# Self attention of one core in a changed order: front part by halves, scores two tiles ahead, one score round of the cross attention one key tile later

## The chip, the cores and the metric

The kernel runs on one core of a Trainium2 chip. The metric is the time of one execution in device microseconds (us); the kernel before has a median of 2081.81 us. The core has five engines with queues of their own that run in order: TensorE (PE, whose weight loads the profile shows as PEld), VectorE (DVE), ScalarE (ACT), GpSimd (POOL) and SyncE (SP), which issues the transfers. They meet only at semaphores.

## What is computed

One layer on 1024 tokens of width 512 (16 batches of 64), with 16 heads of 32, in three parts.

```python
# cross attention: 1601 context tokens a batch, 257 image and 1344 text, own weights and own softmax each
k = rms_norm(linear(ctx_txt, k_w, k_b), norm_k_w);   v = linear(ctx_txt, v_w, v_b)
out = attention(q, k, v) + attention(q, k_img, v_img)
x = x + linear(out, o_w, o_b)
# self attention, 64 tokens a batch; BitLinear: ternary weights, activations rounded to 8 bits a token
sw = 1.0 / clip(mean(abs(w)), 1e-05);      wq = clip(round(w * sw), -1, 1) / sw
sx = 127.0 / clip(max(abs(x), axis=-1));   xq = clip(round(x * sx), -128, 127) / sx
x = x + bitlinear(attention(q, k, v), w_o)       # q, k, v = bitlinear(layernorm(x), w_*), causal mask
# feed forward with Walsh-Hadamard transforms, silu gate, 2048 hidden
```

The change touches the cross attention in one condition and rewrites the order of the self attention. Both kernels compute all of it.

## The kernel before

**Cross attention** (`build_cross`, 0 to 1607 us). Keys and values of each batch are made from the context in five units: units 0 to 2 of 384 columns, unit 3 of 192, and unit 4, the image, of 258. For each unit PE makes four key tiles (`keys`, L938 to L940, twelve products each) and two or three value tiles (`values`, L957 to L959). ACT copies each key tile out twice, as key (L526) and squared (L532); POOL adds the squares (L461, L469), and PE sums them over the partitions (`norms`, L970). Beside that runs the unit before: `previous` calls two rounds of scores (`scores`, L1066, eight heads each), which DVE takes out of PSUM, four products a round (L733). Round 0 stands ahead of the unit's key tiles, round 1 behind key tile 1 (behind key tile 2 in unit 0). In the image unit the rounds are those of the last text unit: after them DVE takes the maxima (`maxima`, L756), and ACT makes the exponent's bias (`negate`, L554) and the first of eight exponentials (`exp`, L566) between key tiles 2 and 3. `weigh` (L1090) multiplies the probabilities of the batch before with its values.

**Self attention** (`build_self`, 1609 to 1777 us) works on eight token tiles of 128. All orders are written out by hand, one list for each engine:

- PE: the output projection of the cross attention (L1520, eight tiles); the turn of the rounded tokens (`turn`, L1529); the row of token scales (L1536); 16 query and key products over 512 tokens each (L1547); eight value products (L1558); then attention, tile by tile. There PE has scores(0) to scores(2) (L1573), and for each t transposes(t) (L1584), scores(t + 3), outputs(t) (L1600). scores(t) waits until DVE has read scores(t - 1): there is one set of score banks, `s_ps`.
- DVE: output bias (L1430), residual and statistics (`residual`, L1419, L1423), normalisation (L97), maxima (`largest`, L1384), rounding (L1399), diagonals for the row of scales (L1442), the query and key products out of PSUM (L1454, L1457), values (L1462); `ternary(n)` (L1404, L1406) rounds weight n of four (query, key, value, output) in two passes. In attention: scores(t) (mask L1470, maxima L1475) and sums(t) (L1480, L1482).
- ACT: absolute sums of the weights, their scaling (L1330), scaling of the tokens (L1345), copies of turned tiles (L1336), then exp (L1357) and the copies of probabilities (L1364) and results (L1373).
- POOL: shift(t) (L1301) subtracts the maxima, divide(t) (L1307) multiplies with the reciprocal sums; then the tile can be transposed.

DVE's attention loop is

```python
scores(0)
for t in range(NT):
    if t + 1 < NT:
        scores(t + 1)
    sums(t)
```

and PE's, which the change leaves as it is,

```python
for t in range(3):
    scores(t)
for t in range(NT):
    transposes(t)
    if t + 3 < NT:
        scores(t + 3)
    outputs(t)
```

## Time and profile before

| | |
|---|---|
| median of 3 runs | 2081.81 us (2081.14 to 2081.86) |
| profiled execution, its own time | 2082.64 us |
| span of its instructions | 2080.6 us |
| PE busy, share of the span | 1986.0 us, 95% |
| DVE, ACT, POOL busy | 1043.7, 877.7, 785.8 us |
| mean granted TensorE clock | 0.97 |
| self attention, first to last PE instruction | 1609.5 to about 1777 us |

Matmuls overlap in their pipeline, so a PE that is busy all the time need not run at its best rate; idle time in front of an instruction and what ended it tell more. The clock column is 1.00 at 2.4 GHz and 0.50 at 1.2 GHz. In a timeline each row has its start, its duration, engine, line, operation, output and inputs, the count, and in brackets the engine's idle time before it with what ended it.

### The profile page before, as it was taken

What the parts mean: (1) busy time and instruction counts of PE and PEld (TensorE: products, weight loads), DVE (VectorE), ACT (ScalarE), POOL (GpSimd) and SP (SyncE); (2) the same over time, 40 slices, a digit from 0 to 9 for tenths busy, and PEclk for the clock granted to TensorE, in tenths of its full rate; (3) what the DMA queues carried; (4) which work ended last, traced back from release to release, by engine and by line L of the source; (5) the groups of instructions that cost most, each with busy time, mean ns of one, the idle gap of its engine ahead of it and who ended that gap; (6) DMA issues with size and microseconds to landing.
All of it is one profiled execution on the core that took longest, in us unless ns stands there. A gap on an engine that the chain in (4) does not pass through costs nothing. (4 is left out here: it accounts for less than half of the span.)

```text
span 2080.6 us, 48323 instructions
## 1 busy us (share of the span) xinstructions
PE 1986.0 (95%) x19784; PEld 1614.6 (78%) x19784; DVE 1043.7 (50%) x2401; ACT 877.7 (42%) x1553; POOL 785.8 (38%) x595
## 2 busy tenths in 40 slices
PE   6999999999999999999999999999998687799999
PEld 6778888888888888888888888888886346578887
DVE  3354546354545545454546354545554674554433
ACT  4253544445262526262544445262525415333222
POOL 3453444354344534452444344344531023132321
PEclk9999999999999999999999999999998775899999
DMA  4155656474747474656656474747473200122221
GB/s 165 35 185 174 189 159 215 146 227 155 230 141 213 151 234 148 207 161 198 183 167 208 153 227 149 236 134 211 149 223 114 83 1 2 59 100 99 81 71 41
DMA packets 207860, 313.57 MB, mean 151 GB/s; under 512 B 62396, under 2 KB 161144, under 8 KB 205208
## 3 DMA queue, kind: packets, MB, share of 16 engines
q1 hardware_dynamic: 206392, 308.35, 46.8%
q8 instruction: 156, 2.56, 0.5%
q10 hardware_dynamic: 1248, 2.14, 0.3%
q14 instruction: 64, 0.52, 0.1%
HBM read 201.73 MB, written 108.69 MB: 149 GB/s over the span
## 5 line engine op out<-in xcount | busy, mean ns | idle before, releaser
L526 ACT ACTIVATE b_kT<-b_kv,b_kbw,b_wqk 128x384 f32<-128x384 f32 (+2 forms) x320 | 198.1, 619 | 834.7 <-PE b_kv L940 830.9
L938 PE MATMUL b_kv<-b_hi,w_hi 128*128 128x384 f32 (+2 forms) x1280 | 417.1, 326 | 16.3 <-DVE w_lo L782 15.7
L940 PE MATMUL b_kv<-b_hi,w_lo 128*128 128x384 f32 (+2 forms) x1280 | 400.9, 313 | 0.5 <-issue 0.5
L939 PE MATMUL b_kv<-b_lo,w_hi 128*128 128x384 f32 (+2 forms) x1280 | 399.9, 312 | 0.0
L665 DVE COPY b_V<-b_kv 128x512 f32<-128x512 f32 (+1 forms) x208 | 143.8, 691 | 450.2 <-PE b_kv L959 450.2
L957 PE MATMUL b_kv<-w_hi,b_hi 128*128 128x512 f32 (+1 forms) x832 | 342.1, 411 | 0.0
L959 PE MATMUL b_kv<-w_hi,b_lo 128*128 128x512 f32 (+1 forms) x832 | 328.2, 394 | 0.0
L958 PE MATMUL b_kv<-w_lo,b_hi 128*128 128x512 f32 (+1 forms) x832 | 327.6, 394 | 0.0
L733 DVE CUSTOM_DVE_ANT_0 b_S<-b_s,b_rb 128x384 f32<-128x384 f32 (+1 forms) x600 | 259.9, 485 | 120.2 <-PE b_o L1090 68.1
L461 POOL TENSOR_TENSOR b_ssum<-b_sq 128x384 f32<-128x384 f32 (+2 forms) x80 | 70.4, 880 | 602.3 <-ACT b_sq L532 602.3
L938 PEld LDWEIGHTS b_kv<-b_hi,w_hi 128*128 128x128 f32 x1280 | 242.1, 189 | 66.2 <-issue 56.6
L566 ACT ACTIVATE b_S<-b_S,b_nm,b_rq 128x256 f32<-128x256 f32 (+2 forms) x256 | 266.0, 1042 | 1.0
L676 DVE STREAM_TRANSPOSE b_S<-b_S 128x1024 f32<-128x1024 f32 (+1 forms) x195 | 227.6, 1203 | 40.8 <-ACT b_S L566 40.8
L418 POOL TENSOR_TENSOR b_lo<-b_raw,b_hi 128x1536 fp32r<-128x1536 f32 (+2 forms) x80 | 236.3, 2954 | 29.4 <-ACT b_hi L541 29.4
L940 PEld LDWEIGHTS b_kv<-b_hi,w_lo 128*128 128x128 f32 x1280 | 242.2, 189 | 0.7 <-issue 0.7
L939 PEld LDWEIGHTS b_kv<-b_lo,w_hi 128*128 128x128 f32 x1280 | 242.7, 190 | 0.0
L959 PEld LDWEIGHTS b_kv<-w_hi,b_lo 128*128 128x128 f32 (+1 forms) x832 | 153.2, 184 | 37.9
L957 PEld LDWEIGHTS b_kv<-w_hi,b_hi 128*128 128x128 f32 (+1 forms) x832 | 153.9, 185 | 31.1 <-issue 3.5
L958 PEld LDWEIGHTS b_kv<-w_lo,b_hi 128*128 128x128 f32 (+1 forms) x832 | 154.0, 185 | 29.5 <-issue 1.9
L469 POOL TENSOR_TENSOR b_ssum<-b_ssum,b_sq 128x384 f32<-128x384 f32 (+2 forms) x160 | 140.2, 877 | 70.0 <-ACT b_sq L532 67.4
L532 ACT ACTIVATE b_sq<-b_kv,b_kb 128x384 f32<-128x384 f32 (+2 forms) x320 | 166.7, 521 | 0.0
L1798 POOL TENSOR_TENSOR f_wlo<-f_wraw,f_whi 128x1024 fp32r<-128x1024 f32 x30 | 72.1, 2403 | 194.0 <-ACT f_whi L1807 194.0
(204 smaller groups left out, 2757.8 us busy)
## 6 DMA issues: line engine op xcount, KB each, us to landing
b_S<-p_spill SPq DMA_DIRECT2D x750, 128.0 KB, 3.0
p_spill<-b_S SPq DMA_DIRECT2D x180, 512.0 KB, 3.4
b_raw<-in_ctx_txt SPq DMA_DIRECT2D x48, 768.0 KB, 5.2
f_wraw<-in_w_up_gate SPq DMA_DIRECT2D x32, 512.0 KB, 3.5
b_raw<-in_ctx_img SPq DMA_DIRECT2D x16, 516.0 KB, 5.3
b_spare<-in_q_w SPq DMA_DIRECT2D x7, 1024.0 KB, 7.7
b_raw<-in_ctx_txt SPq DMA_DIRECT2D x16, 384.0 KB, 4.5
p_spill<-b_S SPq DMA_DIRECT2D x15, 384.0 KB, 6.6
```

The source lines that it names most:

```text
L418: pool.tensor_tensor(lo[slot][:, 0:n], raw[:, 0:n], hi[slot][:, 0:n].bitcast(F32), ALU.subtract).then_inc(lo_done, 1)
L526: nc.scalar.activation(kT[:, oc, 0:n], k_ps[:, 0:n], ACT.Identity, bias=kbw[:, v, oc:oc + 1], scale=wqk[:, v, oc:oc + 1]).then_inc(k_done, 1)
L532: nc.scalar.activation(sq[:, oc % 2, 0:n], k_ps[:, 0:n], ACT.Square, bias=bias).then_inc(sq_done, 1)
L566: nc.scalar.activation(keys, keys, ACT.Exp, bias=nm[:, v, p:p + 1], scale=rq[:, 0, b:b + 1], accum_out=sums[:, v, p:p + 1]).then_inc(eimg_ ...
L676: dve.transpose(tile, tile).then_inc(turn_done, 1)
L733: dve.tensor_tensor_reduce(out=S[:, k0:k0 + keys, p, :], in0=s_ps[p % 4][:, at:UNIT_REAL[u]].rearrange("p (k n) -> p k n", n=BK), in1=rb[: ...
L938: pe.matmul(out, w_hi[:, w, c, o], h[:, c, :], start=c == 0, stop=False)
L939: pe.matmul(out, w_hi[:, w, c, o], l[:, c, :], start=False, stop=False)
L940: last = pe.matmul(out, w_lo[:, w, c, o], h[:, c, :], start=False, stop=c == C - 1)
L957: pe.matmul(out, h[:, c, k], w_hi[:, w, c, :], start=c == 0, stop=False)
L958: pe.matmul(out, h[:, c, k], w_lo[:, w, c, :], start=False, stop=False)
L959: last = pe.matmul(out, l[:, c, k], w_hi[:, w, c, :], start=False, stop=c == C - 1)
```

## The change

1. Cross attention: the second score round stands behind key tile 2 in all units (the third tile, counted from 0), where it stood behind key tile 1 in units 1 to 4. In unit 4 the second group of `weigh` goes with it.
2. Self attention, front part: tiles 0 to 3 and 4 to 7 go as two halves through normalisation, maxima, scaling, rounding, turn, row of scales, query and key products and value products. All products of a half alternate between the banks `c_o0` and `c_o1` (`ITEMS`, `emptied`). The query and key products of half 0 are taken out by DVE in turn with the normalisation and maxima of half 1.
3. The output bias is added by POOL (eight instructions), no longer by DVE; the output projection has six banks (`x1_ps`) where it had two.
4. The values are taken out of PSUM by ACT (`value`), no longer by DVE.
5. All four value products of a half stand ahead of the next half, and attention begins behind the last of all eight. DVE's attention loop is written one tile further ahead: scores(0), scores(1), ternary(3), then scores(t + 2) before sums(t).

```diff
@@ -1158,7 +1158,7 @@
                                 weigh(b - 1, t)
                         for oc in range(C):
                             keys(b, bb, u, slot, oc)
-                            if oc == (1 if u else 2):
+                            if oc == 2:
                                 previous(b, bb, u, 1)
                                 if b:
                                     for t in WEIGHED[u][1]:
...
@@ -1252,6 +1252,7 @@
         o_ps = [ps("c_o0"), ps("c_o1")]
         m_ps = o_ps
         s_ps = ctx.enter_context(nc.psum_tensor("c_s", [P, 4, 512], F32))
+        x1_ps = m_ps + [s_ps[:, i, :] for i in range(4)] + m_ps
 
         const_in = sem("c_const_in")
         ob_in, ob_done = sem("c_ob_in"), sem("c_ob_done")
@@ -1274,6 +1275,13 @@
         N_CONST = 16 * len(CONSTS)
 
         MEANS = (4, 6)
+        H = NT // 2
+
+        def items(half):
+
+            return ([("row", half)] + [("qk", 8 * half + n) for n in range(8)] + [("v", 4 * half + n) for n in range(4)])
+
+        ITEMS = items(0) + items(1)
 
         def flat(slot):
 
...
-                pool.wait_ge(var_done, 1)
-                pool.tensor_tensor(rstd[:, :, 0], rstd[:, :, 1], mhalf[:], ALU.pow).then_inc(rstd_done, 1)
+                pool.wait_ge(ob_in, 16)
+                for t in range(NT):
+                    pool.wait_ge(attn_in[t // 4], 32)
+                    pool.tensor_tensor(x[:, t, :], x[:, t, :], ob_row[:], ALU.add).then_inc(ob_done, 1)
+                for half in range(2):
+                    pool.wait_ge(var_done, half + 1)
+                    ts = slice(H * half, H * half + H)
+                    pool.tensor_tensor(rstd[:, ts, 0], rstd[:, ts, 1], mhalf[:, ts], ALU.pow).then_inc(rstd_done, 1)
 
                 def shift(t):
                     pool.wait_ge(smax_done, t + 1)
...
+                for half in range(2):
+                    act.wait_ge(scale_done, half + 1)
+                    scale(H * half, H * half + H)
+                    transposed(0, H * half, H * half + H)
+                    row(half)
+                    for t in range(H * half, H * half + H):
+                        value(t)
                 exp(0)
                 exp(1)
                 for t in range(NT):
...
+                def variance(half):
+                    me.settle()
+                    ts = slice(H * half, H * half + H)
+                    for t in range(H * half, H * half + H):
+                        me.step(dve.bn_aggr(mv[:, t, :], stats[:, t, :]))
+                    me.settle()
+                    dve.tensor_scalar(rstd[:, ts, 1], mv[:, ts, 1], 1e-5, None, ALU.add).then_inc(var_done, 1)
...
@@ -1481,10 +1515,50 @@
                     me.settle()
                     dve.reciprocal(ssum[:, slot, :], ssum[:, slot, :]).then_inc(ssum_done, 1)
 
+                for t in range(H):
+                    residual(t)
+                means(0)
+                me.step(dve.scalar_tensor_tensor(out=qk_scale[:], in0=wmean[:, 0:1], scalar=SM_SCALE, in1=wmean[:, 1:2],
+                                                 op0=ALU.mult, op1=ALU.mult))
+                variance(0)
+                residual(4)
+                for t in range(H):
+                    normal(t)
+                residual(5)
+                me.settle()
+                for t in range(H):
+                    largest(t)
+                ranges(0)
+                means(1)
+                residual(6)
+                integers(0)
+                ternary(0)
+                residual(7)
+                variance(1)
+                for t in range(H):
+                    diagonal(t)
+                ternary(1)
+                for n in range(8):
+                    projected(n)
+                    if n < H:
+                        normal(H + n)
+                    elif n == H:
+                        me.settle()
+                    if n >= H:
+                        largest(n)
+                ternary(2)
+                ranges(1)
+                integers(1)
+                for t in range(H, NT):
+                    diagonal(t)
+                for n in range(8, 16):
+                    projected(n)
                 scores(0)
+                scores(1)
+                ternary(3)
                 for t in range(NT):
-                    if t + 1 < NT:
-                        scores(t + 1)
+                    if t + 2 < NT:
+                        scores(t + 2)
                     sums(t)
                     if t >= 3:
                         dve.wait_ge(o_done, 2 * (t - 2))
@@ -1514,14 +1588,14 @@
                         pe.wait_ge(abs_done, 2 * half + 3)
...
-                    if t >= 2:
-                        pe.wait_ge(x1_done, t - 1)
+                    if t >= 6:
+                        pe.wait_ge(x1_done, t - 5)
                     for c in range(C):
-                        last = pe.matmul(m_ps[t % 2][:, :], attnT[:, c, t * P:(t + 1) * P], wo[:, c, :], start=c == 0, stop=c == C - 1)
+                        last = pe.matmul(x1_ps[t][:, :], attnT[:, c, t * P:(t + 1) * P], wo[:, c, :], start=c == 0, stop=c == C - 1)
                     last.then_inc(x1_mm, 1)
...
+                def emptied(k):
+
+                    if k < 2:
+                        pe.wait_ge(x1_done, NT - 1 + k)
+                        return
+                    kind, n = ITEMS[k - 2]
+                    pe.wait_ge({"row": row_done, "qk": qk_done, "v": v_done}[kind], n + 1)
+
+                def project(kind, n):
+
+                    k = ITEMS.index((kind, n))
+                    bank = m_ps[k % 2]
+                    emptied(k)
+                    if kind == "row":
+                        for t in range(H * n, H * n + H):
+                            pe.wait_ge(diag_done, t + 1)
+                            pe.matmul(bank[:, (t % H) * P:(t % H + 1) * P], ones[:], diag[:, t % 2, :], start=True, stop=True
+                                      ).then_inc(row_mm, 1)
+                    elif kind == "qk":
+                        half, w, oc = n // 8, n % 8 // C, n % C
+                        pe.wait_ge(wb_done, w + 1)
+                        for c in range(C):
+                            last = pe.matmul(bank[:, :], wb[:, w, c, oc * P:(oc + 1) * P],
+                                             xqT[:, c, half * 512:(half + 1) * 512], start=c == 0, stop=c == C - 1)
+                        last.then_inc(qk_mm, 1)
                     else:
-                        pe.wait_ge(v_done, t - 1)
-                    for c in range(C):
...
+                    turn(0, H * half, H * half + H)
+                    pe.wait_ge(xqT_done, H * half + H)
+                    for kind, n in items(half):
+                        project(kind, n)
                 for t in range(3):
                     scores(t)
                 for t in range(NT):
```

DVE's order around the start of attention, before (L1404 and L1406 are ternary, L1470 and L1475 scores, L1480 and L1482 sums):

```order
L1454 SCALAR_TENSOR_TENSOR c_qT<-c_o,c_qk_scale,c_a_row 128x512 x8
L1457 TENSOR_TENSOR c_kT<-c_o,c_a_row 128x512 x8
L1462 TENSOR_SCALAR c_V<-c_o,c_dq 128x512 x8
L1404 TENSOR_SCALAR wraw<-wraw 128x2048
L1406 TENSOR_SCALAR c_wb<-wraw 128x2048
L1470 TENSOR_TENSOR c_S<-c_s,c_mask 128x1024
L1475 TENSOR_REDUCE c_smax<-c_S 128x16
L1470 TENSOR_TENSOR c_S<-c_s,c_mask 128x1024
L1475 TENSOR_REDUCE c_smax<-c_S 128x16
L1480 TENSOR_REDUCE c_ssum<-c_S 128x16
L1482 RECIPROCAL c_ssum<-c_ssum 128x16
```

The same place of the same engine in the changed kernel (L1428 and L1430 are ternary, L1504 and L1509 scores, L1514 and L1516 sums):

```order
L1496 TENSOR_TENSOR c_kT<-c_o,c_a_row 128x512 x4
L1504 TENSOR_TENSOR c_S<-c_s,c_mask 128x1024
L1509 TENSOR_REDUCE c_smax<-c_S 128x16
L1504 TENSOR_TENSOR c_S<-c_s,c_mask 128x1024
L1509 TENSOR_REDUCE c_smax<-c_S 128x16
L1428 TENSOR_SCALAR wraw<-wraw 128x2048
L1430 TENSOR_SCALAR c_wb<-wraw 128x2048
L1504 TENSOR_TENSOR c_S<-c_s,c_mask 128x1024
L1509 TENSOR_REDUCE c_smax<-c_S 128x16
L1514 TENSOR_REDUCE c_ssum<-c_S 128x16
L1516 RECIPROCAL c_ssum<-c_ssum 128x16
```

Three score tiles and ternary now stand ahead of the first sums, where two score tiles stood.

ACT's order in the front part, before (token scaling, turned tiles, rows of scales, first exponentials):

```order
L1330 ACTIVATE wraw<-wraw,c_wscale 128x2048 x4
L1345 ACTIVATE c_xn<-c_xn,c_xscale 128x512 x8
L1336 COPY c_xqT<-c_t 128x4x128 x8
L1352 COPY c_a_row<-c_s 128x512 x2
L1357 ACTIVATE c_S<-c_S 128x1024 x2
```

And in the changed kernel:

```order
L1344 ACTIVATE wraw<-wraw,c_wscale 128x2048 x4
L1357 ACTIVATE c_xn<-c_xn,c_xscale 128x512 x4
L1350 COPY c_xqT<-c_t 128x4x128 x4
L1362 COPY c_a_row<-c_o 128x512
L1367 ACTIVATE c_V<-c_o,c_dq 128x512 x4
L1357 ACTIVATE c_xn<-c_xn,c_xscale 128x512 x4
L1350 COPY c_xqT<-c_t 128x4x128 x4
```

The four value copies of half 0 stand between the row of scales of half 0 and the token scaling of half 1.

## Rows read from the trace of the kernel before

**Rows 1.** The page, part 1: busy time and share of PE.

```profile
PE 1986.0 (95%) x19784; PEld 1614.6 (78%) x19784; DVE 1043.7 (50%) x2401; ACT 877.7 (42%) x1553; POOL 785.8 (38%) x595
```

**Rows 2.** Groups by form, PE, 200 to 1500 us: busy, mean ns, idle before.

```profile
L970 PE MATMUL b_s<-b_ones,b_ssum 128*128 128x1 f32 x240 | 30.3, 241 | 3.3 <-POOL b_ssum L469 3.3
...
L970 PE MATMUL b_s<-b_ones,b_ssum 128*86 128x1 f32 x84 | 8.7, 218 | 4.4 <-POOL b_ssum L469 4.4
```

**Rows 3.** Timelines of PE, ACT and POOL, one image unit.

```profile
884.09 0.58 PE L1066 MATMUL b_s<-b_kT,b_q 32*64 32x192 f32 x16
...
887.19 0.29 PE L938 MATMUL b_kv<-b_hi,w_hi 128*128 128x258 f32 x1
...
888.55 1.51 ACT L566 ACTIVATE b_S<-b_S,b_nm,b_rq 128x1344 f32<-128x1344 f32 x1
...
890.04 0.75 POOL L469 TENSOR_TENSOR b_ssum<-b_ssum,b_sq 128x258 f32<-128x258 f32 x1
891.11 0.74 POOL L469 TENSOR_TENSOR b_ssum<-b_ssum,b_sq 128x258 f32<-128x258 f32 x1 [0.32 <-ACT b_sq L532]
...
891.91 0.62 PE L970 MATMUL b_s<-b_ones,b_ssum 128*86 128x1 f32 x6 [0.32 <-POOL b_ssum L469]
```

**Rows 4.** Timelines of ACT, DVE and PE, the front part of self attention.

```profile
1638.45 3.90 ACT L1330 ACTIVATE wraw<-wraw,c_wscale 128x2048 f32<-128x2048 f32 x2 [4.05 <-DVE c_wscale L1414]
...
1647.95 4.84 DVE L1384 TENSOR_REDUCE c_amax<-c_xn 128x1 f32<-128x512 f32 x8
...
1653.54 5.01 ACT L1345 ACTIVATE c_xn<-c_xn,c_xscale 128x512 f32<-128x512 f32 x8 [11.20 <-DVE c_xscale L1393]
...
1654.94 1.06 PE L1529 MATMUL c_t<-c_identb,c_xq 128*128 128x128 bf16 x8 [14.94 <-DVE c_xq L1399]
...
1662.73 4.08 PE L1536 MATMUL c_s<-c_diag,c_ones 128*128 128x128 f32 x16
...
1674.22 1.61 DVE L1454 SCALAR_TENSOR_TENSOR c_qT<-c_o,c_qk_scale,c_a_row 128x512 f32<-128x512 f32 x2 [0.27 <-PE c_o L1547]
...
1682.49 7.54 PE L1558 MATMUL c_o<-c_wb,c_xqT 128*128 128x512 bf16 x32
```

**Rows 5.** Timelines of PE, DVE and POOL, attention.

```profile
1690.74 1.22 DVE L1404 TENSOR_SCALAR wraw<-wraw 128x2048 f32<-128x2048 f32 x1
...
1693.13 1.22 DVE L1470 TENSOR_TENSOR c_S<-c_s,c_mask 128x1024 f32<-128x1024 f32 x1
...
1695.68 1.90 POOL L1301 TENSOR_TENSOR c_S<-c_S,c_smax 128x1024 f32<-128x1024 f32 x1 [51.54 <-DVE c_smax L1475]
...
1698.70 1.22 DVE L1480 TENSOR_REDUCE c_ssum<-c_S 128x16 f32<-128x1024 f32 x1 [0.50 <-ACT c_S L1357]
...
1702.25 1.97 PE L1584 MATMUL c_t<-c_ident,c_S 128*128 128x128 f32 x8 [3.96 <-POOL c_S L1307]
...
1716.00 1.97 PE L1584 MATMUL c_t<-c_ident,c_S 128*128 128x128 f32 x8
...
1717.90 1.29 PE L1573 MATMUL c_s<-c_kT,c_qT 32*64 32x64 f32 x64
...
1719.53 3.62 PE L1600 MATMUL c_o<-c_V,c_pt 64*64 64x32 f32 x64 [0.34 <-ACT c_pt L1364]
...
1723.09 1.97 PE L1584 MATMUL c_t<-c_ident,c_S 128*128 128x128 f32 x8
...
1736.13 1.09 PE L1584 MATMUL c_t<-c_ident,c_S 128*128 128x128 f32 x8 [0.37 <-POOL c_S L1307]
```

**Rows 6.** Windows: busy time of PE, PEld, DVE, ACT, POOL, then granted clock.

```profile
1708.00:1712.00 4.00, 4.00 (x92) 3.52 (x88) 0.67 (x1) 2.90 (x5) 1.90 (x1) 0.50 0.00 0
```

**Rows 7.** Timelines of POOL and DVE, feed forward: the two engines side by side.

```profile
1833.48 2.40 POOL L1798 TENSOR_TENSOR f_wlo<-f_wraw,f_whi 128x1024 fp32r<-128x1024 f32 x1 [7.55 <-ACT f_whi L1807]
...
1833.95 2.48 DVE L1855 TENSOR_TENSOR f_h_lo<-f_h,f_h_hi 128x512 fp32r<-128x512 f32 x1 [0.90 <-ACT f_h_hi L1819]
1836.35 0.68 DVE L1859 TENSOR_TENSOR f_wd_lo<-f_wdraw,f_wd_hi 128x512 fp32r<-128x512 f32 x1
```

140 lines of the change are left out of this document (58 added, 82 removed).

## The prediction

> **What bounds the kernel now.** I read the page first: PE is busy for 1986.0 of 2080.6 us [rows 1], so time can be won or lost only where PE waits or where it is the last link of a chain. Then the groups by form for the cross attention: between 200 and 1500 us PE stands still in front of one kind of work, the sum of the squares in `norms`; the waits are 4.4 us in front of the image unit's form and 3.3 us in front of the 384-column form [rows 2], about 0.3 us each, once a batch. Then the timelines. One image unit [rows 3] shows the wait's chain: ACT copies key tile 3 out only after the first exponential, which starts at 888.55 and takes 1.51, so that POOL has to wait 0.32 us for its square, does its last addition from 891.11 on, and PE starts at 891.91, 0.32 us late. In the self attention [rows 4, 5] PE has less to do, and each step hangs on DVE or ACT until attention. In attention one tile takes 7.09 us (transposes at 1716.00 and at 1723.09), filled by PE's 1.97 + 1.29 + 3.62 us and a wait of 0.34; the clock granted there is 0.50, that is 1.2 GHz [rows 6]. So attention is PE-bound now, by little.
>
> **Cross attention.** Nothing is added; the second score round (with the second group of weighing in the image unit) changes places with one key tile. In the image unit round and weighing start at 884.09, and key tile 3 starts at 887.19, so key tile and round with weighing take about 1.5 us each. The round moves from 884.09 to about 885.6; DVE's maxima move with it to about 887.8, where ACT's exponential can start at 888.2 (it has 0.33 for the bias ahead of it), 0.35 us before now. ACT is no longer held up by key tile 2, which PE ends 1.5 us earlier. The square of key tile 3 comes 0.35 us earlier, POOL no longer waits for it, and its two additions run back to back from 890.04 on (2 x 0.75, [rows 3]); PE loses its wait of 0.32 us. In units 1 to 3 (48 rounds) the moved round is not waited for: DVE empties the four products of a round long before the value tiles end, and the wait in front of the 384-column form comes from POOL, behind ACT's cast, which stands before the moved place. I cost these at nothing; their cover is the key tile and the value tile that PE still does behind the round, before anything asks for DVE. Gain: 16 x 0.32 = **-5.1 us**. Bounds: 0, and -8 if the other wait went too (4.4 + 3.3 for the stretch read, [rows 2]).
>
> **Front part of the self attention.** The six banks of the output projection gain nothing, since PE ran through it without idle time. POOL's bias additions lie beside it. I follow the chain from the scaling of the weights on ACT. DVE's second `means` comes some 0.5 us earlier, so ACT's second pair of scalings (3.90 us, now from 1638.45) ends at about 1641.9 [rows 4]. Only behind them does ACT scale tokens: four at 0.63 us (5.01 for eight), to 1644.4, last rounding 1644.9. DVE stood in that wait, and now does ternary(0) (1690.74 to 1693.13, so 2.4 us for both passes, [rows 5]), residual(7) with its statistics and the variance of four tiles, an estimate of 2.0 from DVE's 0.8 and 0.6 us for 512 elements (1.61 for two, 4.84 for eight, [rows 4]) and some small ones: 1649.4. Four rows of scales at 0.51 (4.08 for eight): 1651.7. ternary(1) to 1653.7. Then eight products that DVE takes out at 0.7 to 0.8 us with a normalisation or a maximum of 0.5 to 0.6 behind each: 1.3 us each, where PE alone needs 0.94 (7.54 for eight): 1664.0. ternary(2), without which no value product may start: 1666.4. Four value products: 1670.2, last copy on ACT 1670.8; only now does ACT scale tiles 4 to 7: 1673.3. The last two turned tiles and their copies, at 0.6 us and less a step, about 2.5: 1675.8. Four rows: 1677.9. Twelve products at 0.94: 1689.2, and 1.5 more for the first two, which fall behind a thin stretch and so at the lower clock. scores(0), 0.9: 1691.6. The two halves thus overlap little: PE's last value product ends some 0.7 us later than now (7.54 behind 1682.49). But DVE no longer has ternary(3) in front of scores(0): it starts at about 1691.7 where it started at 1693.13 [rows 5]: **-1.4 us**. Bounds: -4.4 with the full clock throughout (1.5 less for products, 1.0 for the rows, 0.5 for the turns), +2.4 if the value products of half 0 come at the lower clock (at most 4 x 0.94 = 3.8 more).
>
> **Start of attention.** Now the first transposes start 9.12 us behind scores(0) on DVE (1693.13 to 1702.25). In the changed order: scores(0) 2.5 (to the shift at 1695.68); scores(1), whose products need DVE's reading and then 1.28 on PE, ends at 5.1; ternary(3) 2.4; scores(2) 2.5: 10.0; from the start of sums over divide to the transposes 3.55 (1698.70 to 1702.25, [rows 5]): 13.5. **+4.4 us.** Beside that, shift(1) on POOL is released in the instant in which ternary(3) starts. In the feed forward a DVE subtraction that started during a POOL instruction took 2.48 us and ended 0.55 behind it, where one of the same size alone took 0.68 [rows 7]. Whether the rounding pass, with one input, is held up too, no row shows. If the second pass has to wait for shift(1), that is up to 1.90 us [rows 5]; if not, 0. Nothing in the rows decides; I take the middle, **+1.0**.
> The Trainium skill (SBUF — State Buffer, Who interferes with whom) has a rule for it: DVE instructions in a two-port mode, tensor_scalar among them, share a port pair with GpSimd that whoever comes first holds for the whole instruction. By that rule the second pass would find shift(1) in front of it, and the forecast would be 0.9 us higher; without such a lock 1.0 lower. The subtraction [rows 7] agrees with the rule for two inputs in SBUF.
>
> **The attention loop.** This is the large term. PE's order is unchanged: scores(t + 2) stands behind transposes(t - 1). DVE now takes scores(t + 2) before sums(t), and transposes(t) need sums(t) and divide(t). So from one transposition to the next there is one closed chain: from the start of transposes to scores on PE 1.90 (1716.00 to 1717.90), scores 1.29, DVE's mask and maxima 2.5, from sums over divide to the transposes 3.55: **9.25 us** [rows 5]. outputs(t - 1) with 3.62 us fits beside it (1.97 + 1.29 + 0.34 + 3.62 = 7.2). In the order before, DVE took scores(t + 1) there, whose products were a whole tile old, and PE's 7.09 us set the pace. The chain holds for t = 1 to 5, as long as there are scores left: 5 x 9.25 = 46.3, where transposes(0) to transposes(5) took 33.9 (1702.25 to 1736.13): **+12.4 us**. Behind that no scores are left and PE sets the pace as now; but before, tile 5 had the full clock for a moment (transposes in 1.09 instead of 1.97, [rows 5]), which a PE with 2 us of idle time in each tile should not get: **+0.6**. The clock: with the full one the chain is 1.0 + 0.9 + 2.5 + 3.55 = 8.0 (transposes in 1.09, [rows 5], scores in 0.9 by the same ratio or a little above). I take the half clock, since PE had it even when it was busy throughout [rows 6].
>
> **Sum.** -5.1 - 1.4 + 4.4 + 1.0 + 12.4 + 0.6 = +11.9 us. Against the profiled execution's own 2082.64 that is 2094.5; this execution lies 0.8 above the median of 2081.81, so against the median **2093.7 us**, 0.57% slower. About 0.2% (4.2 us) is what a measurement of this kernel can tell from no change.
>
> **Rivals.**
> *A. The clock stays full.* Four tiles are worked on at a time, PE gets work from 1643 on where it lay idle until 1654.94 [rows 4], and this might carry the full clock through to the end of attention. Then: cross -5.1, front -4.4, start +4.0 (scores(1) on PE 0.4 shorter), loop 5 x 8.0 - 33.9 = +6.1, tail -5.4 (two transposes by 0.88, one outputs by 0.5 and two by 1.56 shorter, the latter an estimate from 3.62 and the ratio of 1.97 to 1.09, [rows 5]): -4.8, that is **2077.0**, faster. It decides from about four fifths of attention at 1.00 on; against it speaks the 0.50 at full busy time [rows 6]. Chance 0.06.
> *B. The full clock for part of attention.* Three tiles of the loop at 8.0 and a short tail: about -7 against the forecast, **2087**. Chance 0.08.
> *C. The value products of half 0 and what follows them fall on the half clock,* because PE idles behind the eighth product until ternary(2) is done, some 3 us. Up to 3.8 more: **2097**. Chance 0.12.
> *D. The moved round disturbs units 1 to 3* (DVE gets its four products up to 3 us later and may be late for the values): at 0.1 to 0.2 us in 48 units 5 to 10 more and the gain gone, **2106**. Against it: the four products are short beside the key and the value tile behind them. Chance 0.04.
> *E. The loop's chain is looser than I read it,* so that PE's 7.09 stays the pace: -11, **2083**, no change. It needs DVE to take sums(t) before scores(t + 2), which neither the code nor the order of its queue has. Chance 0.05.
> The forecast keeps 0.65.
>
> **Numbers.** The range takes the forecast with its bounds (contention 0 to 1.9, cross -8 to 0, front) and rivals B and C: 2086 to 2099. Faster: A, 0.06. Same (2077.6 to 2086.0): E and a little of B and of A's neighbours, 0.09. Slower: 0.85.
>
> **What would show it.** In the changed profile the transposes should start 9.2 to 9.3 us apart from tile 0 to tile 5, with DVE's sums directly behind its maxima and PE idle some 2 us in front of each; at a granted 0.50. DVE's first mask should start at about 1691.7 less the 5 us won earlier, the first transposes 13.5 to 15.4 behind it. The 0.32 in front of the image unit's `norms` should be gone and the waits of the 384-column form still be there. Value copies on ACT should stand in front of the token scaling of half 1, and PE idle in front of value product 0. I am wrong if the pace of the transposes stays near 7.1, or if the loop runs at 1.00.

## The result and the profile after

The changed kernel is slower: 2090.6 us in the median of five runs (2087.7 to 2091.4) against 2081.1 for the kernel before beside it; the ratio is 1.0048, 95% interval 1.0031 to 1.0065, so some 10 us (6.5 to 13.5). The forecast was 2093.7 with a range from 2086 to 2099. The profiled execution took 2087.73 us, the shortest of its five; its span is 2085.9, mean granted clock 0.971. In the trace I put the same marks as in the prediction and take the differences.

| Stretch (us) | before | after | difference | forecast |
|---|---|---|---|---|
| start to first product of the self attention | 1609.5 | 1601.7 | -7.8 | -5.1 |
| from there to DVE's first mask | 83.6 | 82.2 | -1.4 | -1.4 |
| first mask to first transposes | 9.1 | 14.7 | +5.6 | +4.4 and +1.0 |
| transposes 0 to 5 | 33.9 | 46.0 | +12.2 | +12.4 |
| transposes 5 to 7 | 12.7 | 13.3 | +0.6 | +0.6 |
| from there to the end of the span | 331.7 | 328.0 | -3.8 | 0 |

The page's part 1 of the changed kernel, beside [rows 1]: PE is busy for 3 us less and the span is 5 us longer, so the loss is time in which PE waits, not work of PE.

```profile
PE 1983.1 (95%) x19781; PEld 1610.5 (77%) x19784; DVE 1039.6 (50%) x2391; ACT 882.7 (42%) x1561; POOL 795.3 (38%) x604
```

**Cross attention.** PE's waits between 100 and 1560 us, "us in total, times, longest". Before:

```profile
PE b_s L970 <- POOL b_ssum L469: 9.4, 29, 1.1
```

After:

```profile
PE b_s L970 <- POOL b_ssum L469: 5.1, 16, 1.2
```

Thirteen waits of 0.3 us are gone, those of the image unit; the waits of the 384-column form [rows 2] stayed. That is 4.3 us, but the self attention starts 7.8 earlier. The windows show what else differs (columns: PE, PEld, DVE, ACT and POOL busy, then the granted clock). Before:

```profile
208.00:220.00 12.00, 11.68 (x107) 9.77 (x107) 4.56 (x17) 9.99 (x16) 2.10 (x4) 0.86 0.20 70
795.00:805.00 10.00, 9.85 (x96) 7.96 (x97) 3.75 (x14) 8.43 (x13) 1.87 (x4) 0.83 0.18 71
1577.00:1589.00 12.00, 9.13 (x115) 7.19 (x116) 8.77 (x29) 11.97 (x32) 0.00 (x0) 0.72 0.73 267
```

After:

```profile
53.00:63.00 10.00, 10.00 (x79) 8.02 (x81) 2.18 (x6) 0.00 (x0) 4.25 (x5) 0.83 0.03 10
208.00:220.00 12.00, 11.93 (x118) 10.42 (x118) 5.07 (x18) 11.34 (x19) 1.83 (x4) 1.00 0.20 72
795.00:805.00 10.00, 10.00 (x71) 8.54 (x69) 4.89 (x15) 9.35 (x16) 1.25 (x3) 1.00 0.06 15
1577.00:1589.00 12.00, 10.49 (x248) 8.54 (x247) 6.82 (x15) 8.71 (x26) 3.77 (x2) 1.00 0.81 317
```

A mean of 0.83 over 10 us is a third of it at half the clock, 3.4 us; 0.72 over 12 is 6.7. So before 1600 us the execution before had 13.5 us of that and the one after 3.4. PE was busy in nearly all of them (9.13 of 12 us in the last), and half the clock costs half of the time: an estimate of some 5 us of the 7.8. With the 4.3 us of waits that is 9.3, so the two together explain the 7.8 only to within 1.5 us. Such stretches stand in other places in other executions, and are part of the reason why runs of one kernel lie several us apart.

**Start of attention.** Timelines of DVE, POOL and PE, changed kernel:

```profile
1683.95 1.22 DVE L1504 TENSOR_TENSOR c_S<-c_s,c_mask 128x1024 f32<-128x1024 f32 x1 [3.79 <-PE c_s L1648]
...
1688.73 1.22 DVE L1428 TENSOR_SCALAR wraw<-wraw 128x2048 f32<-128x2048 f32 x1
1689.98 2.81 DVE L1430 TENSOR_SCALAR c_wb<-wraw 128x2048 bf16<-128x2048 f32 x1
1692.71 1.21 DVE L1504 TENSOR_TENSOR c_S<-c_s,c_mask 128x1024 f32<-128x1024 f32 x1
...
1686.51 1.90 POOL L1315 TENSOR_TENSOR c_S<-c_S,c_smax 128x1024 f32<-128x1024 f32 x1 [44.92 <-DVE c_smax L1509]
1688.89 2.81 POOL L1315 TENSOR_TENSOR c_S<-c_S,c_smax 128x1024 f32<-128x1024 f32 x1 [0.49 <-DVE c_smax L1509]
...
1698.62 1.97 PE L1659 MATMUL c_t<-c_ident,c_S 128*128 128x128 f32 x8 [9.66 <-POOL c_S L1321]
```

Read the second and third row with the second of POOL. ternary(3)'s first pass and shift(1) start together, 0.16 us apart; POOL needs 2.81 us instead of 1.90, as if it had begun only when the pass ended at 1689.95. The second pass needs 2.81 instead of 1.23, as if it had begun only when shift(1) ended at 1691.70. Both fit to within 0.15 us: the two engines work one after the other.

**Loop.** One tile of the changed kernel, timelines of PE and POOL:

```profile
1716.99 1.97 PE L1659 MATMUL c_t<-c_ident,c_S 128*128 128x128 f32 x8 [3.71 <-POOL c_S L1321]
1718.89 1.29 PE L1648 MATMUL c_s<-c_kT,c_qT 32*64 32x64 f32 x64
1720.11 3.62 PE L1675 MATMUL c_o<-c_V,c_pt 64*64 64x32 f32 x64
1726.21 1.97 PE L1659 MATMUL c_t<-c_ident,c_S 128*128 128x128 f32 x8 [2.48 <-POOL c_S L1321]
...
1724.26 1.90 POOL L1321 TENSOR_TENSOR c_S<-c_S,c_ssum 128x1024 f32<-128x1024 f32 x1 [5.46 <-DVE c_ssum L1516]
```

From transposes to transposes 9.22 us (9.25 forecast, 7.09 before [rows 5]), and PE waits 2.48 of them for POOL's division.

### The profile page after: what moved, and what is told of

It reads as the page before. It is cut to its first block and busy times, and to the rows that moved or that the text cites. A ratio compares the mean times of both kernels' runs of the same rounds, so it can differ in the third digit from the quotient of the medians.

```text
span 2085.9 us, 48357 instructions
## 1 busy us (share of the span) xinstructions
PE 1983.1 (95%) x19781; PEld 1610.5 (77%) x19784; DVE 1039.6 (50%) x2391; ACT 882.7 (42%) x1561; POOL 795.3 (38%) x604
## 5 line engine op out<-in xcount | busy, mean ns | idle before, releaser
L959 PE MATMUL b_kv<-w_hi,b_lo 128*128 128x512 f32 (+1 forms) x832 | 328.0, 394 | 0.0
```

Source lines behind the costliest of these rows:

```text
L959: last = pe.matmul(out, l[:, c, k], w_hi[:, w, c, :], start=False, stop=c == C - 1)
```

## The experiments

All times are medians beside the kernel before on the same chip, 2080.8 to 2081.0 us in each of the three sets. An interval is that of the ratio. A difference "by the ratio" is the ratio's distance from 1 times 2081; it can differ from that of the medians by up to 2 us.

### The condition alone

```diff
-                            if oc == (1 if u else 2):
+                            if oc == 2:
```

> The kernel before with the cross attention's condition alone: second score round behind key tile 2 in all units, self attention as before. Theory: the gain of the cross attention is the wait of 0.32 us in front of the image unit's sum of squares and what PE loses by starting again behind it (pitch of the twelve products 0.69 against 0.23 us, so 0.46 a batch in all): 15 to 16 x 0.46 = 7 us, about 2074. My prediction had 5.1 (2076.0). Rival: the 7.8 us by which the self attention starts earlier in the changed kernel's trace (1601.5 against 1609.3) are in part the two half clock windows of 3.4 us that the execution before had in the cross attention and the one after had not (one each there); then at most 5, and the start of the self attention here within 5 us of 1609.3. The waits of the 384 column form stay in both cases.

Measured 2076.5 us, ratio 0.9974 (0.9963 to 0.9985): -5.4 us by the ratio, -4.5 by the medians. The rival held: this execution had the first two of the three half clock stretches of the profiled one before, and its self attention starts at 1604.6, 4.9 us earlier. The third stretch was half as long here:

```profile
1573.00:1585.00 12.00, 9.53 (x169) 7.59 (x169) 8.36 (x29) 11.97 (x33) 0.00 (x0) 0.86 0.78 289
```

So some 1.7 of the 4.9 are again the clock (an estimate from 0.86 here and 0.72 before, over 12 us each). The 7 us of the expectation were wrong: I had taken the pitch behind a wait as lost time on top. The waits:

```profile
PE b_s L970 <- POOL b_ssum L469: 5.1, 16, 1.1
```

### The condition in the image unit alone

```diff
-                            if oc == (1 if u else 2):
+                            if oc == (2 if u in (0, UNITS - 1) else 1):
```

> The kernel before with the second score round behind key tile 2 in units 0 and 4 (the image) alone; units 1 to 3 keep it behind key tile 1. Theory: the whole gain of the condition lies in the image unit; the 48 rounds of units 1 to 3 are moved for nothing, neither gain nor loss. PE's waits in front of the sum of squares fall from 9.4 to 5.1 us between 100 and 1560 as with the whole condition, and the time is 2076.5 within 2. Rival: the moved rounds of units 1 to 3 cost something (the waits fell by 4.3 only, with the pipeline's start behind each 7 us would be due) or bring something: then this kernel is over 2 us faster or slower than the one with the whole condition (2076.5).

Measured 2076.7 us, 0.9980 (0.9966 to 0.9994), against 2076.5 for the whole condition. The waits:

```profile
PE b_s L970 <- POOL b_ssum L469: 4.7, 14, 1.1
```

The gain lies in the image unit; moving the other 48 rounds does nothing that can be measured (both intervals are some 3 us wide to either side).

### DVE two tiles ahead, and nothing else

The kernel before with

```diff
                 scores(0)
+                scores(1)
                 for t in range(NT):
-                    if t + 1 < NT:
-                        scores(t + 1)
+                    if t + 2 < NT:
+                        scores(t + 2)
```

> The kernel before with one edit: DVE takes scores(0) and scores(1) ahead of the loop and scores(t + 2) in it, so two tiles ahead; ternary(3) stays in front of scores(0); cross attention and front part as before. Theory: the chain of 9.2 us a tile does not need the changed front part: transposes 0 to 5 take 46.1 where they took 33.9 (+12.2), the first one starts 11.1 behind scores(0) where it was 9.1 (+2.0), tail +0.6: +14.8, about 2096. Rival: the pace of 9.22 comes from something that the halves bring (less work in front, another clock, the order of the value copies): then this kernel keeps 7.1 a tile and loses at most 3 us.

Measured 2093.7 us, 1.0069 (1.0056 to 1.0081): +14.4 by the ratio and +12.7 by the medians, where 14.8 was expected. PE's transposes:

```profile
1701.70 1.97 PE L1585 MATMUL c_t<-c_ident,c_S 128*128 128x128 f32 x8 [5.97 <-POOL c_S L1307]
...
1710.86 1.97 PE L1585 MATMUL c_t<-c_ident,c_S 128*128 128x128 f32 x8 [2.42 <-POOL c_S L1307]
...
1720.08 1.97 PE L1585 MATMUL c_t<-c_ident,c_S 128*128 128x128 f32 x8 [3.86 <-POOL c_S L1307]
```

First mask at 1690.57, first transposes 11.1 behind it, then 9.16 and 9.22: the pace belongs to DVE's order alone, not to the halves.

### The chain opened on PE's side

```diff
                 for t in range(NT):
-                    transposes(t)
                     if t + 3 < NT:
                         scores(t + 3)
+                    transposes(t)
                     outputs(t)
```

> The changed kernel with one edit: PE issues scores(t + 3) ahead of transposes(t), where it stood behind it. DVE still takes scores two tiles ahead. Theory: the loss in attention is the closed chain transposes(t - 1), scores(t + 2) on PE, mask and maxima, sums, divide, transposes(t) (9.22 us a tile). With the scores ahead of the transposes it is open: DVE finds its scores ready, the transposes come 7.1 us apart again, 12 us less from tile 0 to tile 5, in all about 2078.5; the first transposes still start 14.7 behind scores(0). Rival: DVE itself, which has to do mask, maxima and sums of different tiles between two divisions, or the port that POOL shares with it, is the bound when it works two tiles ahead: then the pace stays at 9 us or falls by less than 0.7, and the time stays at 2087 or above.

Measured 2081.2 us, 1.0003 (0.9994 to 1.0012), 9.3 less than the changed kernel (its profiled execution, 2074.67, was its shortest). The transposes:

```profile
1697.09 1.97 PE L1659 MATMUL c_t<-c_ident,c_S 128*128 128x128 f32 x8 [3.28 <-POOL c_S L1321]
1699.74 3.62 PE L1675 MATMUL c_o<-c_V,c_pt 64*64 64x32 f32 x64 [0.68 <-ACT c_pt L1380]
1703.29 1.29 PE L1648 MATMUL c_s<-c_kT,c_qT 32*64 32x64 f32 x64
1704.51 1.97 PE L1659 MATMUL c_t<-c_ident,c_S 128*128 128x128 f32 x8
...
1730.44 1.97 PE L1659 MATMUL c_t<-c_ident,c_S 128*128 128x128 f32 x8
```

Transposes 0 to 5 take 33.35 us (46.0 in the changed kernel). DVE still works two tiles ahead with the same instructions, so it was the closed chain and not DVE's load. The time is 2.7 above the expected. Two things lie in that gap and this run does not separate them: scores(t + 3) now stands behind outputs(t - 1), so that between transposes and outputs PE waits 0.68 for ACT's copy; and the clock. The run with both faults mended, below, has the same order of PE at the half clock throughout.

### ternary(3) in DVE's wait

The changed kernel with

```diff
+                ternary(3)
                 scores(0)
                 scores(1)
-                ternary(3)
```

> The changed kernel with one edit: ternary(3) ahead of scores(0) instead of behind scores(1). Theory: in the changed kernel DVE waits 3.79 us in front of its first mask for scores(0) of PE, since ACT takes the values out; ternary(3) with 2.5 us fits into that wait and moves nothing there. Behind scores(1) it costs 2.4 and the port that POOL's shift(1) and its passes share another 1.2 (shift(1) 2.81 instead of 1.90, second pass 2.81 instead of 1.23). So the first mask stays 82.0 us behind the start of the self attention, the first transposes come 11.1 behind it instead of 14.7 (as in the kernel before with scores two tiles ahead, 11.13), shift(1) is back at 1.90, and the time is 3.5 less than the changed kernel's 2090.6: 2087. The pace stays 9.2. Rival (the reading of my prediction): ternary(3) in front of scores(0) is on the path with its 2.4: first mask at 84.4, gain 1.2 only (contention), 2089.4.

Measured 2088.1 us, 1.0036 (1.0023 to 1.0049). Timelines of DVE, POOL and PE:

```profile
1681.24 1.22 DVE L1428 TENSOR_SCALAR wraw<-wraw 128x2048 f32<-128x2048 f32 x1
1682.49 1.23 DVE L1430 TENSOR_SCALAR c_wb<-wraw 128x2048 bf16<-128x2048 f32 x1
1685.12 1.23 DVE L1504 TENSOR_TENSOR c_S<-c_s,c_mask 128x1024 f32<-128x1024 f32 x1 [1.40 <-PE c_s L1648]
...
1690.19 1.23 DVE L1504 TENSOR_TENSOR c_S<-c_s,c_mask 128x1024 f32<-128x1024 f32 x1 [0.21 <-PE c_s L1648]
...
1690.06 1.90 POOL L1315 TENSOR_TENSOR c_S<-c_S,c_smax 128x1024 f32<-128x1024 f32 x1 [0.48 <-DVE c_smax L1509]
...
1696.12 1.12 PE L1659 MATMUL c_t<-c_ident,c_S 128*128 128x128 f32 x4 [5.97 <-POOL c_S L1321]
```

The first mask starts 82.2 us behind the start of the self attention (1602.9), as in the changed kernel, and DVE still waits 1.40 in front of it. From mask to transposes it is 11.0 us instead of 14.7. In this front part, where ACT takes the values out, ternary(3) is free ahead of scores(0) and costs 3.7 behind scores(1): 2.4 of its own, less some 0.3 that DVE would have waited for scores(2) (0.21 in the row at 1690.19), and 1.6 of collision (2.81 against 1.23 for the second pass). The median moved by 2.5, where 3.5 was expected; the scatter of both medians covers the difference. The masks, which read PSUM and one array of SBUF, ran beside POOL's shift without a longer duration on either side (1690.06 and 1690.19).

### What is left without the two ahead: halves and condition

The changed kernel with

```diff
+                ternary(3)
                 scores(0)
-                scores(1)
-                ternary(3)
                 for t in range(NT):
-                    if t + 2 < NT:
-                        scores(t + 2)
+                    if t + 1 < NT:
+                        scores(t + 1)
```

> The changed kernel with DVE's attention list of the kernel before: ternary(3) ahead of scores(0), scores one tile ahead. What is left of the change is the cross attention's condition and the front part by halves. Theory: start and pace of attention as before (transposes 9.1 behind scores(0), 7.1 us apart), scores(0) starts 2.4 us later than in the changed kernel for ternary(3), so the front part is worth -1.4 + 2.4 = +1.0 against before and the cross attention -7: about 2075, one us or so above the kernel with the cross attention's condition alone. Rival: the front part by halves pays (or costs) by the clock it leaves to attention: then attention's half clock stretches differ from before by some us, and this run differs from the one with the condition alone by over 3 us.

Measured 2074.6 us, 0.9964 (0.9951 to 0.9978), faster than before and than the changed kernel. DVE's wait again hides ternary(3):

```profile
1683.31 1.22 DVE L1428 TENSOR_SCALAR wraw<-wraw 128x2048 f32<-128x2048 f32 x1
1684.56 1.23 DVE L1430 TENSOR_SCALAR c_wb<-wraw 128x2048 bf16<-128x2048 f32 x1
...
1687.18 1.23 DVE L1504 TENSOR_TENSOR c_S<-c_s,c_mask 128x1024 f32<-128x1024 f32 x1 [1.40 <-PE c_s L1647]
```

The first mask lies 82.0 us behind the start of the self attention (1605.2), not 84.4 as the expectation had it.

### The halves alone

The same, and

```diff
-                            if oc == 2:
+                            if oc == (1 if u else 2):
```

> The changed kernel with the cross attention's condition and DVE's attention list of the kernel before (ternary(3), scores(0), scores one tile ahead): what is left of the change is the front part by halves. Theory: the front part is worth 2 us by itself, because ternary(3) lies in DVE's wait for scores(0): first mask 82 us behind the start of the self attention where it was 83.6 to 84.5, first transposes 9.1 behind it: 2079. Rival: nothing or the +1.0 that the terms of my prediction give with ternary(3) put back: 2081 to 2082; the 1.9 us between the kernel with condition and front and that with the condition alone were scatter.

Measured 2080.3 us, 1.0006 (0.9993 to 1.0019): inconclusive. Against the condition alone (2074.6 and 2076.5) the halves gain 1.9, here 0.6 by the medians and nothing by the ratio. The traces have 83.7 us to the first mask here and 82.0 above, against 83.6 to 84.5 in four kernels with the old front part. The two kernels have the same front part, and of the 1.7 us between their traces 1.1 lie in the first 16 products of the output projection, which met more of the half clock here. Halves with the new condition (PE):

```profile
1605.18 8.80 PE L1593 MATMUL c_o<-b_spare,attnT 128*128 128x512 f32 x16 [4.31 <-PEq L268]
```

Halves alone:

```profile
1607.22 9.90 PE L1593 MATMUL c_o<-b_spare,attnT 128*128 128x512 f32 x16 [4.33 <-PEq L268]
```

Counted from the end of the output projection, the first mask lies 52.2 and 52.7 us behind in these two and 53.1 to 53.4 in the four with the old front part. The halves with ACT's value copies are worth between 0 and 2 us; more the runs don't tell.

### Two ahead with both faults mended

Both edits from above together:

```diff
+                ternary(3)
                 scores(0)
                 scores(1)
-                ternary(3)
...
-                    transposes(t)
                     if t + 3 < NT:
                         scores(t + 3)
+                    transposes(t)
```

> The changed kernel with two edits: PE issues scores(t + 3) ahead of transposes(t), and ternary(3) stands ahead of scores(0). Theory: what scores two tiles ahead cost is then only the start: 2.0 us (first transposes 11.1 behind the first mask against 9.1), the pace is 7.1 at the half clock: 2.0 above the kernel with scores one tile ahead (2074.6), so 2077. Rival: with both repaired, two tiles ahead pay, since DVE's scores are never late: the transposes come closer together than 7.1 where the clock is full, and the time is at or below 2074.6.

Measured 2078.0 us, 0.9979 (0.9964 to 0.9994): 3.4 above one tile ahead by the medians, of two sets whose intervals overlap. First mask 1684.6, first transposes 1695.3 (10.7), 1.6 later than with one tile ahead. Behind that the transposes come 7.4 us apart, not 7.1, at the half clock throughout, because PE waits longer for ACT's copy:

```profile
1705.38 3.63 PE L1675 MATMUL c_o<-c_V,c_pt 64*64 64x32 f32 x64 [0.68 <-ACT c_pt L1380]
```

Transposes 0 to 7 take 50.0 us, where they take 49.3 with one tile ahead at the same clock. The traces speak against the rival: scores two tiles ahead bring nothing at a pace that PE sets, and cost their start and, in this order of PE, 0.8 us of the loop.

### Value products last

The kernel with halves, condition and one tile ahead, and further:

```diff
-            return ([("row", half)] + [("qk", 8 * half + n) for n in range(8)] + [("v", 4 * half + n) for n in range(4)])
+            return [("row", half)] + [("qk", 8 * half + n) for n in range(8)]
...
+        VALUES = [("v", t) for t in range(NT)]
+        ITEMS = items(0) + items(1) + VALUES
...
-                ternary(2)
                 ranges(1)
+                ternary(2)
                 integers(1)
```

PE and ACT take VALUES behind both halves.

> An attempt to beat all: cross attention's condition, front part by halves, DVE's attention list of the kernel before; and the value products of both halves behind all query and key products. DVE takes the ratios of half 1 ahead of ternary(2), ACT scales tiles 4 to 7 ahead of all value copies. Theory: PE no longer idles 4.4 us in front of value product 0 for ternary(2), and ACT's scaling of tiles 4 to 7 lies beside ternary(2): half 1 starts 2.4 + 3.8 earlier and 3.8 of value products come back behind it: -2 us against 2074.6, so 2072.5, first mask 80 behind the start of the self attention. Rival: the chain scaling, rounding, turn, row of half 1 sets the start of its products whatever stands in front, PE idles longer there and gets the half clock for the products of half 1: 2074.5 or above.

Measured 2065.8 us, 0.9931 (0.9910 to 0.9952), and once more, in another set:

> The kernel with the value products last once more, beside the three others on one chip. Theory: 2065.8 within 2, transposes 0 to 7 in 42 to 43 us (the clock pattern of attention follows from the order of the work in front and repeats). Rival: the six runs were a lucky set, attention has the half clock throughout in this profile, and the median is 2072 or above.

Measured 2070.4 us, 0.9944 (0.9927 to 0.9961). Both are faster than before and than the changed kernel, the second level with the last kernel below. Both expectations missed the time: the first by 6.7 us, the second by 4.6. In the changed kernel ACT scales the tokens of half 1 behind the value copies, and PE waits in front of the values, then of the turn (timelines of PE and ACT):

```profile
1651.94 1.04 PE L1629 MATMUL c_o<-c_xqT,c_wb 128*128 128x512 bf16 x4 [0.15 <-DVE c_kT L1496]
1657.40 5.21 PE L1635 MATMUL c_o<-c_wb,c_xqT 128*128 128x512 bf16 x16 [4.42 <-DVE c_wb L1430]
1664.57 0.89 PE L1603 MATMUL c_t<-c_identb,c_xq 128*128 128x128 bf16 x8 [1.97 <-issue]
...
1663.23 2.55 ACT L1357 ACTIVATE c_xn<-c_xn,c_xscale 128x512 f32<-128x512 f32 x4
```

With the values last, repeated run:

```profile
1657.67 1.04 PE L1629 MATMUL c_o<-c_xqT,c_wb 128*128 128x512 bf16 x4 [0.15 <-DVE c_kT L1497]
1664.37 1.01 PE L1603 MATMUL c_t<-c_identb,c_xq 128*128 128x128 bf16 x8 [5.66 <-issue]
...
1661.24 2.56 ACT L1358 ACTIVATE c_xn<-c_xn,c_xscale 128x512 f32<-128x512 f32 x4 [11.58 <-DVE c_xscale L1468]
```

From the start of the last product of half 0 to the turn of tile 4 it was 12.6 us (1651.94 to 1664.57) and is 6.7. The four value products come back behind; the first mask starts 79.2 us (78.7 in the first run) behind the start of the self attention, where it was 82.0: 2.8 to 3.3 gained, 2 expected. The rest comes in attention. Windows of 49 us from the first transposes on, one tile ahead, values behind each half:

```profile
1696.00:1745.00 49.00, 44.10 (x816) 40.40 (x818) 25.91 (x31) 20.96 (x32) 24.95 (x14) 0.50 0.01 2
```

Values last, first run:

```profile
1694.00:1743.00 49.00, 41.22 (x896) 37.13 (x896) 26.65 (x32) 23.25 (x37) 25.01 (x14) 0.67 0.01 3
```

Values last, repeated:

```profile
1696.00:1745.00 49.00, 42.32 (x860) 38.33 (x862) 26.18 (x32) 23.25 (x36) 24.69 (x13) 0.60 0.01 3
```

At 0.50 the transposes 0 to 7 take 49.3 us, at 0.60 45.0, at 0.67 42.3. The expectation of 42 to 43 for the repeated run was too firm. The two medians differ by 4.6 us for one and the same kernel, and the clock differs with them: the six runs of the first set have mean granted clocks of 0.974 to 0.979, those of the second 0.972 to 0.976.

### Values last, old condition

```diff
-                            if oc == 2:
+                            if oc == (1 if u else 2):
```

> The fastest kernel so far (front part by halves, value products of both halves last, scores one tile ahead; 2065.8) with the cross attention's condition of the kernel before. Theory: parts add up: 4 to 5 us more for the cross attention, 2070.5; attention's transposes 0 to 7 still lie 42 to 43 us apart (49.3 with the value products of half 0 in front of half 1), because the order of the front part leaves attention more of the full clock, wherever the self attention starts. Rival: that clock hung on the moment at which the self attention started in that execution; moved by 4 us attention has the half clock throughout, the transposes lie 49 apart, and the time is 2077.

Measured 2075.7 us, 0.9975 (0.9963 to 0.9987): 5.3 above its neighbour with the new condition, so the condition's 5 us add to this front part too; the 2070.5 itself was missed. Transposes 0 to 7 take 46.5 us, between theory and rival, so the order of the work alone does not decide the clock in attention; the profiled execution of the kernel before, with the old front part, had 46.6 too. What else decides it no run here shows.

### Only DVE and ACT reordered

One tile ahead, PE's values behind each half as in the changed kernel, and on DVE and ACT

```diff
-                ternary(2)
                 ranges(1)
+                ternary(2)
                 integers(1)
...
                     scale(H * half, H * half + H)
+                    if half:
+                        for t in range(H):
+                            value(t)
                     transposed(0, H * half, H * half + H)
                     row(half)
-                    for t in range(H * half, H * half + H):
-                        value(t)
+                for t in range(H, NT):
+                    value(t)
```

> As the kernel with the value products last, but PE's order of the changed kernel: four value products behind each half's query and key products. Only DVE (ratios of half 1 ahead of ternary(2)) and ACT (scaling of tiles 4 to 7 ahead of the value copies of half 0) are reordered; scores one tile ahead. Theory: that takes ACT's 2.5 us and part of ternary(2) off the chain, but PE still waits for ternary(2) in front of value product 0 and does the four (3.8) before it turns tiles 4 to 7: 1 to 2 us better than 2074.6, so 2073, and attention keeps the half clock. Rival: ACT's place was the whole of it: first mask 79 behind the start of the self attention, transposes 42 apart, 2066.

Measured 2069.4 us, 0.9946 (0.9929 to 0.9963), level with values last on the same chip (2070.4), and between the 2073 of the theory and the 2066 of the rival. The first mask lies 79.1 us behind the start, as the rival had it, but attention kept the half clock, as the theory had it:

```profile
1690.00:1739.00 49.00, 44.42 (x822) 40.72 (x824) 25.68 (x31) 20.92 (x32) 24.72 (x14) 0.50 0.01 2
```

So the front's 3 us come from what DVE and ACT do ahead of half 1 (ratios ahead of ternary(2), token scaling ahead of the value copies), and PE's order of values is not needed for them. Which of the two lists is needed was not run apart. This execution, 2073.1, was the longest of its six; whether the others had a better clock in attention stays open.

## Why the prediction was right, and where it was not

**Loop, +12.4.** Right, 12.2 in the changed kernel and the same (46.0 against 33.9) with DVE's list alone. The links were all in rows: 1.90 + 1.29 + 2.5 + 3.55. Breaking one of them, PE's scores behind the transposes, gave it back. A part of the 12.4 is not the ring, though: the profiled execution before had the full clock in part of tiles 4 and 5. Five kernels with one tile ahead whose attention had the half clock throughout take 35.0 to 35.1 us for transposes 0 to 5, so that at the same clock the ring costs 11.0. The half clock held but for two stretches of 3.4 us, which fell on the outputs of tiles 1 and 4, where PE had slack: the pace stayed 9.2.

**Start, +4.4 and +1.0.** The sum is right, 5.6, the two parts are not: 4.0 without the collision (1.9 for scores(1), 11.0 against 9.1, and 2.1 for ternary(3)) and 1.6 for it. Between the bounds 0 and 1.9 I took 1.0, which was too little; it was made good by scores(1), which had the full clock on PE (0.90 instead of 1.28). Nor had I seen that both passes collide: the first holds shift(1) up by 0.9, and then shift(1) the second by 1.6. The Trainium skill (SBUF — State Buffer, Who interferes with whom) has an exclusive hold of a port pair by whoever comes first; by that rule the trace agrees, 2.81 and 2.81 being just one instruction behind the other, and the masks beside the shift (1.23 and 1.90) agree with its exception for one input in SBUF. The bound of 1.9 that stood beside that rule was nearer to the 1.6 measured than my 1.0.

**Front part, -1.4.** The number was right, the reason was wrong. The step "DVE no longer has ternary(3) in front of scores(0)" failed: with ternary(3) put back the first mask stays at 82.0 to 82.2 us. My own chain had PE's scores(0) end at 1691.6 behind four value products of 3.8 us together, which ACT takes out; so DVE stands idle for some 4 us there, and ternary(3) in that gap is free. The end of scores(0) on PE shows what the 1.4 us are. Before:

```profile
1689.96 0.91 PE L1573 MATMUL c_s<-c_kT,c_qT 32*64 32x64 f32 x64
```

After:

```profile
1683.00 0.91 PE L1648 MATMUL c_s<-c_kT,c_qT 32*64 32x64 f32 x64
```

Before, the mask (1693.13) starts 2.3 us behind that end, because DVE still has its last value copies and ternary(3) to do; after (1683.95), it starts with it. Those 2.3 us are DVE's, and they are gone because ACT took the value copies. PE itself ends scores(0) later: 81.4 us behind the start of the self attention before, 82.2 after, although the output projection met less of the half clock (30.5 us before, 29.8 after). So the halves gave PE nothing, and -1.4 is -2.2 and +0.8. This is read from the rows; ACT's value copies without the halves were not run. Following the chain to that point and then asking DVE what it did in the gap would have shown the best edit: leave ternary(3) where it was, worth 3.7 us.

**Cross attention, -5.1.** Right in size by the condition alone (-5.4 by the ratio, -4.5 by the medians, 5.3 between two kernels that differ in nothing else). The waits themselves fell by 4.3. An estimate with the clock taken out agrees with them: take from the start of the self attention half of the half clock time that lies ahead of it, and it is 1602.7 to 1604.4 in the four traces with the old condition and 1597.8 to 1601.4 in the ten with the moved round, 3.8 us between the means. The changed kernel's 7.8 is not to be read as this term. Rival D is out: without the moved rounds of units 1 to 3 nothing changes.

**Tail, +0.6.** As measured. Its reason, that a PE with 2 us of idle time in each tile should not get the full clock, is no rule: the same loop had two stretches of it (above), only not at these tiles. That the rest of the program came out 3.8 us shorter was not forecast. The lag behind before is 9.1 us at the last transposes, 8.9 at the transform's first turn, 7.2 at the feed forward's first product and 5.4 at the last one. The first 1.9 of it go with the clock (13.7 us at half of it from 1781.5 on before, 10.2 from 1790.2 on after); of the other 1.8, a single wait of 1.5 for `f_h_lo` was there before and not after.

**Sum.** +11.9 forecast; single parts measured: -5.4 (condition), +14.4 (two ahead), +2.5 to 3.7 (ternary(3)), 0 to -2 (halves) make +9.5 to +12.7; the changed kernel has +10. By the medians the first two are -4.5 and +12.7, the sum is +8.7 to +11.9 and the changed kernel has +9.4. Rivals A and B did not come about: attention's clock was 0.57 over 50 us as before. Rival C did in part: PE stood idle for 4.42 us in front of value product 0, and the values of half 0 took 5.2 instead of 3.7 us, 1.5 of the up to 3.8 that C had and inside the bound of +2.4; PE reached the end of scores(0) all the same when the chain said, because half 0's query and key products ended earlier than in it.

## What to carry to other kernels

Working further ahead on one engine pays only if the engine that feeds it is ahead as well: follow one item around all queues, and where the new order closes a ring, its length is the new pace. Before an instruction is moved off a path, look whether it would still be on it: here it would have lain in a wait of 3.8 us, and was put where it cost 2.1 us and a collision of 1.6. And read a term from the run that has only that term: two traces of kernels that differ elsewhere differ by their clock stretches too.

## What the runs showed of the hardware that was not expected

- TensorE was granted half the clock (0.50, 1.2 GHz) for 78 us on end, from the start of attention until behind it, and in 49.0 us of these it was busy for 44.1 (halves with one tile ahead). In kernels with other work in front the same stretch had 0.60 and 0.67. The Trainium skill (TensorE: Matmul & The Clock Gate, Part 1: The HAM clock gate) lets activity release the throttle; by that sentence alone a PE that is busy nine tenths of the time should not stay at half the clock, and here the measurement decides.
- In the cross attention, with PE busy almost throughout, single stretches of 3.4 us at half the clock appear in places that change from one execution to the next, one to four of them before 1570 us in twelve of the traces and none in two. The runs of the kernel before lie 11 to 16 us apart within each set, and the clock goes with it: in the widest set the two fastest of 29 (2071.4 and 2072.4 us) had mean granted clocks of 0.976 and 0.979, the two slowest (2085.2 and 2087.4) of 0.969 and 0.967. A difference of 0.010 in the mean is some 42 us more at half the clock, by an estimate up to 21 us longer if PE were busy in all of them, so the clock can account for these 14.
- A DVE pass of 2048 elements with one input and a POOL instruction exclude each other for their whole length (POOL's 1.90 became 2.81 behind the first pass, the second pass's 1.23 became 2.81 behind POOL), while DVE's mask and maxima beside the same POOL instruction cost neither anything.
